# A routed feed-forward stage on one core: four slot-row buffers instead of two, routing tables written later, and the activation turned on VectorE and ScalarE instead of TensorE

## The chip, the cores and the metric

The kernel runs on one core of one Trainium2 chip. Its time is device microseconds of one execution, and the number that stands for a kernel is the median of its runs. The profiled execution is a single one, and the sums of this document are made against it. Names used for the engines: PE is TensorE (PEld its weight loads), DVE is VectorE, ACT is ScalarE, POOL is GpSimd, SP is SyncE, which only issues DMAs here. All data are fp32.

## The reference, cut to what matters

```python
x = x + attn(cond(x, f, f, w, u, c), W_in, b_in, W_gate, b_gate, lam)   # scans and two 256x256 products
x = x + ffn(cond2(x, f, f, w2, u2, c), w_router, wg, wu, wd, sg, su, sd)

def ffn(x, w_router, wg, wu, wd, sg, su, sd):     # 1024 tokens of 256; E=8 experts, I=640, top 2
    scores = sigmoid(x @ w_router.T)
    topk_w, topk_i = top_k(scores, 2);  topk_w /= topk_w.sum(-1)
    gate = silu(einsum('th,eih->tei', x, wg));  up = einsum('th,eih->tei', x, wu)
    out  = einsum('te,teh->th', comb(topk_w, topk_i), einsum('tei,ehi->teh', gate * up, wd))
    sgate, sup = silu(x @ sg), x @ su              # two shared experts see every token
    return out + (sgate * sup) @ sd
```

`cond` is a forward and a backward linear scan over 256 time steps with exponentials around it. The input is 4 batches of 256 tokens by 256 channels.

## The kernel before, in words

**First half (to about 186 us).** A loop over the four batches holds activations transposed, channels on the partitions. DVE does the scans and the gates, ACT the exponentials and tanh, PE the two projections and, one batch behind, the two shared experts: ten chunks of gate and up (`shared_gate_up`), then `shared_down` into the bank `psB`. A chunk from the fifth on waits until DVE has finished the product of the chunk four before it (`shared_act`, L818 and L824), as there are four PSUM banks for them.

After the last batch DVE computes the routing: scores, the best two experts of each token, and a slot number for each of the 2048 (token, expert) rows. With the slot numbers ready (`sb_slot_idx`, L995), POOL scatters the token rows to the DRAM tensor `slots` with 16 indirect DMAs (L465). DVE then goes on with tables: which expert each slot tile uses (`sb_visit_expert_i`, read by PE), the row numbers of second experts (`sb_second_rows`, read by POOL), and the expert of each slot (`sb_slot_expert`). After the tables come the ten `shared_act` of the last batch.

**Second half: the slot tiles.** `slots` is 20 tiles of 128 rows, each row 256 channels and four numbers (first expert, two weights, token). Most tiles belong to one expert. Four are mixed: the upper 64 rows use another expert, whose weights POOL gathers into one of two buffers (`second_weights`, L471, 1.97 MB each). The tiles run in the order `ORDER`; the mixed ones are the 4th, 6th, 10th and 12th. For the tile at position t:

- SP loads it into one of two buffers `sb_slot_rows` (L386 for the first two, L392 for the others). The load of t waits until PE has transposed tile t-2 (`s_xt_done`) and DVE has read its weights (`s_w_done`).
- PE transposes its rows (`slot_x`, L1222), ACT copies them to `sb_slot_x_t` (L666; L680 for the first two).
- PE multiplies with gate and up weights (`gate_up`, L1228, or L1229 and L1230 for the two halves of a mixed tile). Gate comes first, and when it is done ACT takes the Silu (L672) while PE does up. DVE multiplies both (L1058).
- PE transposes the 128x640 product in five blocks (`act_t`, L1254), ACT copies them out of PSUM (L676), PE multiplies with the down weights (`down`, L1228 again, reading `sb_shared_act`).
- DVE applies the slot weight (`weighted`, L1067) into one of four buffers and writes the token numbers; POOL adds the rows to `out` with an indirect DMA (L479), one for a tile and two for a mixed one, each waiting for the one before it.

Nothing is scheduled by a tool: each engine's order is that of the code. PE's, for t from 1 to 19, is transposes of tile t+1, `act_t` of t-1, `gate_up` of t, `down` of t-1. ACT's is copy of the turned product of t-1, copy of tile t+1, Silu of t. DVE's is the slot weights of t, the product of t, then `weighted` of t-1.

## Time and profile before

| | |
|---|---|
| runs | 363.44 us median of 3 (360.45 to 366.21) |
| the profiled execution | 362.34 us, its span 360.4 us, mean granted TensorE clock 0.961 |
| busy | PE 297.7 us (83%), PEld 218.1 (61%), DVE 186.5 (52%), ACT 122.0 (34%), POOL 75.5 (21%) |
| from the first slot matmul (186.20 us) to the end (360.4 us) | 174.2 us |
| DMA | 42.30 MB, mean 117 GB/s |

The span is from the first to the last instruction. "Idle before" names the time an engine stood still ahead of a group of instructions and what ended it. A granted clock of 1.00 is TensorE at 2.4 GHz, and 0.50 is 1.2 GHz. A matmul in fp32 appears as two entries of the trace.

### The profile page before, as it was taken

To read this page: it belongs to the slowest core of one execution; us is meant where nothing else is said; L and a number is where in the kernel's file an instruction comes from. 1 tells how busy PE (TensorE), PEld (TensorE's weight loads), DVE (VectorE), ACT (ScalarE), POOL (GpSimd) and SP (SyncE) were. 2 spreads that over 40 slices of the span, in tenths; PEclk is the share of its full clock that TensorE was granted. 3 is DMA by queue.
4 is the path that set the end of the run, shared out by engine and by line. 5 is a ranking of instruction groups with operands and counts; after the bars stand their busy time and mean duration, and the time that the engine had idled before them with its cause. 6 is when DMAs were issued, how large, how long until landed. Compare 5 with 4: busy or idle time off the path is not lost. (4 is left out here: it accounts for less than half of the span.)

```text
span 360.4 us, 4231 instructions
## 1 busy us (share of the span) xinstructions
PE 297.7 (83%) x1336; PEld 218.1 (61%) x1336; DVE 186.5 (52%) x448; ACT 122.0 (34%) x224; POOL 75.5 (21%) x91
## 2 busy tenths in 40 slices
PE   0363969898989898959992999979699999999980
PEld 0242858776878687748861665445456566677660
DVE  5989889988999899695201021212111322122210
ACT  6043736664666466102020122111112112121210
POOL 5815000000000000047520022214132323311311
PEclk9995899999999999998998799989999999999997
DMA  8999910000000003994258012453633132331121
GB/s 242 440 335 412 429 73 0 0 31 0 0 0 29 1 0 113 382 385 173 96 169 350 1 31 44 98 184 60 230 44 44 31 44 35 56 44 31 15 29 15
DMA packets 14993, 42.30 MB, mean 117 GB/s; under 512 B 1664, under 2 KB 12160, under 8 KB 13184
## 3 DMA queue, kind: packets, MB, share of 16 engines
q1 hardware_dynamic: 10032, 28.80, 22.0%
q0 software_dynamic: 4800, 13.14, 14.9%
q10 hardware_dynamic: 144, 0.14, 0.3%
q8 instruction: 10, 0.16, 0.2%
q14 instruction: 7, 0.06, 0.0%
HBM read 32.96 MB, written 9.12 MB: 117 GB/s over the span
## 5 line engine op out<-in xcount | busy, mean ns | idle before, releaser
L1135 PE MATMUL ps<-sb_x_t,sb_weights 128*128 128x256 f32 x320 | 73.2, 386 | 10.2 <-DVE sb_shared_act L824 10.2
L1228 PE MATMUL ps<-sb_weights,sb_slot_x_t 128*128 x192 | 74.6, 539 | 0.3 <-ACT sb_slot_x_t L680 0.3
L1135 PEld LDWEIGHTS ps<-sb_x_t,sb_weights 128*128 128x128 f32 x320 | 61.2, 194 | 20.4 <-DVE sb_shared_act L824 12.2
L1058 DVE TENSOR_TENSOR sb_shared_act<-sb_shared_act,ps 128x640 f32<-128x640 f32 x20 | 16.4, 822 | 105.3 <-PE ps L1228 88.2
L479 POOL DMA_INDIRECT out<-sb_weighted,sb_slot_token_idx x24 | 37.4, 1557 | 121.3 <-DVE sb_slot_token_idx L1074 64.9
L1228 PEld LDWEIGHTS ps<-sb_weights,sb_slot_x_t 128*128 128x128 f32 x192 | 36.6, 198 | 33.9 <-issue 33.1
L465 POOL DMA_INDIRECT slots<-sb_x_rows,sb_slot_idx x16 | 15.6, 977 | 129.8 <-DVE sb_slot_idx L995 125.2
L1146 PE MATMUL ps<-sb_weights,sb_shared_act 128*128 128x256 f32 x160 | 37.0, 383 | 5.4 <-DVE sb_shared_act L824 5.4
L676 ACT COPY sb_shared_act<-ps 128x640 f32<-128x640 f32 x20 | 13.9, 693 | 74.8 <-PE ps L1254 74.8
L1228 PE MATMUL ps<-sb_weights,sb_shared_act 128*128 x160 | 37.7, 382 | 0.9 <-ACT sb_shared_act L676 0.9
L1146 PEld LDWEIGHTS ps<-sb_weights,sb_shared_act 128*128 128x128 f32 x160 | 29.8, 190 | 11.6 <-DVE sb_shared_act L824 7.8
L1228 PEld LDWEIGHTS ps<-sb_weights,sb_shared_act 128*128 128x128 f32 x160 | 30.0, 190 | 6.5 <-issue 2.7
L672 ACT ACTIVATE sb_shared_act<-ps 128x640 f32<-128x640 f32 x20 | 14.1, 704 | 52.6 <-PE ps L1228 42.1
L1154 PE MATMUL ps<-sb_weights,sb_ident 128*128 128x256 f32 x28 | 11.1, 579 | 23.2 <-DVE sb_weights L765 15.2
L602 ACT ACTIVATE sb_tanh_gate<-ps 128x256 f32<-128x256 f32 x40 | 14.5, 379 | 39.4 <-DVE sb_shared_act L824 25.0
L1067 DVE TENSOR_SCALAR sb_weighted<-ps,sb_slot_weight 128x256 f32<-128x256 f32 x20 | 9.7, 484 | 29.0 <-PE ps L1228 23.3
L1154 PEld LDWEIGHTS ps<-sb_weights,sb_ident 128*128 128x128 f32 x28 | 8.2, 303 | 25.4 <-issue 15.1
L818 DVE SCALAR_TENSOR_TENSOR sb_gate_times_tanh<-sb_tanh_gate,ps 128x256 f32<-128x256 f32 x40 | 16.5, 412 | 5.9 <-ACT sb_tanh_gate L602 5.9
L745 DVE TENSOR_TENSOR_SCAN sb_weights<-sb_weights 128x515 f32<-128x515 f32 x16 | 18.8, 1217 | 0.4
L742 DVE TENSOR_TENSOR_SCAN sb_weights<-sb_weights 128x515 f32<-128x515 f32 x16 | 18.7, 1208 | 0.0
L1229 PE MATMUL ps<-sb_weights,sb_slot_x_t 128*64 x48 | 18.0, 525 | 0.0
L1230 PE MATMUL ps<-sb_weights,sb_slot_x_t 128*64 128x512 f32 (+1 forms) x48 | 18.0, 525 | 0.0
(188 smaller groups left out, 370.0 us busy)
## 6 DMA issues: line engine op xcount, KB each, us to landing
sb_weights<-wall SPq DMA_DIRECT2D x10, 1920.0 KB, 14.3
slots<-sb_zero_row SPq DMA_DIRECT2D x1, 2600.0 KB, 23.9
sb_slot_rows<-slots SPq DMA_DIRECT2D x20, 130.0 KB, 2.2
out<-sb_base_rows SPq DMA_DIRECT2D x4, 256.0 KB, 6.2
sb_weights<-fT SPq DMA_DIRECT2D x1, 768.0 KB, 5.9
sb_weights<-xT SPq DMA_DIRECT2D x1, 768.0 KB, 7.3
out<-sb_weighted,sb_slot_token_idx POOLq DMA_INDIRECT x24, 3.8
sb_weights<-fT SPq DMA_DIRECT2D x1, 256.0 KB, 3.5
```

The lines of the kernel that those rows point to most:

```text
L465: g.indirect_dma_start(slots, bass.IndirectOffsetOnAxis(SLI[:, j:j + 1], axis=0), XR[:, tt, :], None).then_inc(s_rows_done, 16)
L479: g.indirect_dma_start(out, bass.IndirectOffsetOnAxis(TI[:, k:k + 1], axis=0), YB[:, t % NYB, :], None, compute_op=ALU.add).then_inc(s_acc ...
L742: last = v.tensor_tensor_scan(SBK[:, k, ::-1], D[L][:, ::-1], EK[:, k, ::-1], 0.0, ALU.mult, ALU.add)
L745: last = v.tensor_tensor_scan(SF[:, k, :], D[L], EK[:, k, :], 0.0, ALU.mult, ALU.add)
L818: v.scalar_tensor_tensor(TGG[:, c % 2, :], TG[:, c % 2, :], 1.0, PS[:, c % 4, 0:T], ALU.add, ALU.mult).then_inc(s_tgg_done, 1)
L1058: v.tensor_tensor(GA, SG, psGU[p][:, I:2 * I], ALU.mult).then_inc(s_ga_done, 1)
L1135: last = mm(PS[:, c % 4, g * T:(g + 1) * T], WE[:, E + j, a0:a0 + P], X2T[:, hc, :], start=(hc == 0), stop=(hc == CC - 1))
L1146: last = mm(psB[:, tt * C:(tt + 1) * C], ACTS[:, j, ic, tt * P:(tt + 1) * P], WE[:, E + j, a0:a0 + C], start=False, stop=(j + tt + ic == N ...
L1154: mm(PS[:, 0, 0:T], IDENT[:, :], XA[:, 0, 0:T], start=True, stop=True)
L1228: return mm(out_cols, lhsT, wflat[:, bass.ds(e * WCOLS + a0, n)], start=start, stop=stop)
L1229: mm(out_cols[0:HALF, :], lhsT[:, 0:HALF], wflat[:, bass.ds(e * WCOLS + a0, n)], start=start, stop=stop)
L1230: return mm(out_cols[HALF:P, :], lhsT[:, HALF:P], WB[m % 2][:, a0:a0 + n], start=start, stop=stop)
```

## The change

Three things are edited.

1. **Four slot-row buffers.** `sb_slot_rows` has `NXS = 4` places with a semaphore each. The first four tiles are loaded at once, and the load of tile t waits for tile t-4. POOL waits for all four first loads before it starts the gathers of second weights.
2. **Late tables.** The ten `shared_act` of the last batch stand right behind the slot numbers, ahead of the tables of experts.
3. **The activation is turned without PE.** `act_t` is gone from PE and ACT. DVE turns the 128x640 product with one `transpose`, which turns every 32x32 block in place, into `GB` (memory of `w_in`, no longer needed). What remains is to move blocks between groups of 32 partitions: 16 copies of 32 partitions by 5x32 elements, one for each pair (q, r) of a source and a destination group. DVE does six of them and ACT ten. `GAT` has two buffers.

```diff
             v.tensor_tensor(GA, SG, psGU[p][:, I:2 * I], ALU.mult).then_inc(s_ga_done, 1)
+            dve.wait_ge(s_ga_done, t + 1)
+            if t:
+                dve.wait_ge(s_att_done, t)
+                dve.wait_ge(s_atd_done, t)
+            v.transpose(GB, GA).then_inc(s_gb_done, 1)
+            dve.wait_ge(s_gb_done, t + 1)
+            if t >= 2:
+                dve.wait_ge(s_dn_done, t - 1)
+            for q, r in BY_DVE:
+                dst, src = shifted(p, q, r)
+                last = v.tensor_copy(dst, src)
+            last.then_inc(s_atd_done, 1)
...
+        def shift(t, p):
+            act.wait_ge(s_gb_done, t + 1)
+            if t >= 2:
+                act.wait_ge(s_dn_done, t - 1)
+            for q, r in BY_ACT:
+                dst, src = shifted(p, q, r)
+                last = a.copy(dst, src)
+            last.then_inc(s_att_done, 1)
...
+    def shifted(p, q, r):
+        src = GB[q * QUAD:(q + 1) * QUAD, :].rearrange("p (i r j) -> p i r j", r=NQ, j=QUAD)[:, :, r, :]
+        dst = GAT[p][r * QUAD:(r + 1) * QUAD, :].rearrange("p (i q j) -> p i q j", q=NQ, j=QUAD)[:, :, q, :]
+        return dst, src
+    BY_DVE = [(q, q) for q in range(NQ)] + [(0, 1), (1, 0)]
+    BY_ACT = [(q, r) for q in range(NQ) for r in range(NQ) if (q, r) not in BY_DVE]
...
-        def act_t(t):
-            pe.wait_ge(s_ga_done, t + 1)
-            for ic in range(IC):
-                last = nc.tensor.transpose(psA[:, ic * P:(ic + 1) * P], GA[:, ic * P:(ic + 1) * P], IDENT[:, :])
-            last.then_inc(s_at_done, 1)
...
         def down(t, p):
             pe.wait_ge(s_att_done, t + 1)
+            pe.wait_ge(s_atd_done, t + 1)
...
-        for t in range(2, NTILES):
-            sp.wait_ge(s_xt_done, t - 1)
-            sp.wait_ge(s_w_done, t - 1)
-            sp.dma_start(XS[:, t % 2, :], tiles[:, ORDER[t], :]).then_inc(xs[t % 2], 16)
+        for t in range(NXS, NTILES):
+            sp.wait_ge(s_xt_done, t - NXS + 1)
+            sp.wait_ge(s_w_done, t - NXS + 1)
+            sp.dma_start(XS[:, t % NXS, :], tiles[:, ORDER[t], :]).then_inc(s_xs[t % NXS], 16)
```

How the order moves, at three places. **VectorE, right behind the slot numbers**; before (the tables go on for some twenty more rows, and the shared products follow them):

```order
L995 CAST sb_slot_idx<-sb_slot_f 128x16
L997 TENSOR_TENSOR sb_compare_odd<-sb_iota_visits,sb_full_and_odd_up_to 128x64
L999 TENSOR_SCALAR sb_full_and_odd_up_to<-sb_full_and_odd_up_to,sb_mixed_visits 128x8
L1000 TENSOR_SCALAR sb_is_mixed<-sb_iota_visits,sb_mixed_visits 128x4
L1002 TENSOR_TENSOR sb_compare<-sb_iota_visits,sb_full_and_odd_up_to 128x160
```

and now, where ten pairs of the second and third row stand ahead of the first table:

```order
L1009 CAST sb_slot_idx<-sb_slot_f 128x16
L832 SCALAR_TENSOR_TENSOR sb_gate_times_tanh<-sb_tanh_gate,ps 128x256
L838 TENSOR_TENSOR sb_shared_act<-sb_gate_times_tanh,ps 128x256
L832 SCALAR_TENSOR_TENSOR sb_gate_times_tanh<-sb_tanh_gate,ps 128x256
L838 TENSOR_TENSOR sb_shared_act<-sb_gate_times_tanh,ps 128x256
...
L1014 TENSOR_TENSOR sb_compare_odd<-sb_iota_visits,sb_full_and_odd_up_to 128x64
```

The shared products have passed the tables, and the slot numbers stand where they stood.

**ScalarE, one slot tile in the loop**; before, and then now:

```order
L672 ACTIVATE sb_shared_act<-ps 128x640
L676 COPY sb_shared_act<-ps 128x640
L666 COPY sb_slot_x_t<-ps 128x256
L672 ACTIVATE sb_shared_act<-ps 128x640
```

```order
L681 ACTIVATE sb_shared_act<-ps 128x640
L689 COPY sb_shared_act<-sb_w_in 32x5x32 x10
L675 COPY sb_slot_x_t<-ps 128x256
L681 ACTIVATE sb_shared_act<-ps 128x640
```

Ten narrow copies stand in the place of one wide one, between the Silu of one tile and that of the next.

**VectorE, one slot tile in the loop**; before, and then now:

```order
L1047 TENSOR_SCALAR sb_slot_weight_tmp<-sb_slot_rows,sb_slot_expert 128x1
L1049 COPY sb_slot_token<-sb_slot_rows 128x1
L1051 TENSOR_TENSOR sb_slot_weight<-sb_slot_weight_tmp,sb_slot_rows 128x1
L1058 TENSOR_TENSOR sb_shared_act<-sb_shared_act,ps 128x640
L1067 TENSOR_SCALAR sb_weighted<-ps,sb_slot_weight 128x256
L1074 CAST sb_slot_token_idx<-sb_slot_token 128x1
```

```order
L1060 TENSOR_SCALAR sb_slot_weight_tmp<-sb_slot_rows,sb_slot_expert 128x1
L1062 COPY sb_slot_token<-sb_slot_rows 128x1
L1064 TENSOR_TENSOR sb_slot_weight<-sb_slot_weight_tmp,sb_slot_rows 128x1
L1071 TENSOR_TENSOR sb_shared_act<-sb_shared_act,ps 128x640
L1076 STREAM_TRANSPOSE sb_w_in<-sb_shared_act 128x640
L1082 COPY sb_shared_act<-sb_w_in 32x5x32 x6
L1092 TENSOR_SCALAR sb_weighted<-ps,sb_slot_weight 128x256
L1099 CAST sb_slot_token_idx<-sb_slot_token 128x1
```

The transpose and six copies stand between the product of tile t and the weighting of tile t-1.

## Rows read from the trace of the kernel before

**Rows 1.** Timeline of PE, one slot tile: start us, us, engine, line, operation, names.
```profile
207.47 0.38 PE L1222 MATMUL ps<-sb_ident,sb_slot_rows 128*128 128x128 f32 x2
207.69 0.71 PE L1254 MATMUL ps<-sb_ident,sb_shared_act 128*128 128x128 f32 x5
208.23 4.46 PE L1228 MATMUL ps<-sb_weights,sb_slot_x_t 128*128 x12
212.53 2.32 PE L1228 MATMUL ps<-sb_weights,sb_shared_act 128*128 x10
214.69 0.38 PE L1222 MATMUL ps<-sb_ident,sb_slot_rows 128*128 128x128 f32 x2
```

**Rows 2.** Waits of PE in the slot stage: us in total, times, longest us.
```profile
PE ps L1222 <- DMA sb_slot_rows<-slots: 12.1, 3, 7.1
```

**Rows 3.** Windows: stretch, its length, busy by engine (count), then PEclk, DMA share, GB/s.
```profile
197.85:205.31 7.46, 7.46 (x19) 4.38 (x20) 0.00 (x0) 1.63 (x3) 0.00 (x0) 0.68 0.00 1
239.71:246.60 6.89, 6.89 (x19) 3.76 (x19) 0.00 (x0) 1.67 (x3) 2.79 (x2) 0.75 0.21 36
290.00:340.00 50.00, 50.00 (x208) 32.80 (x207) 11.75 (x41) 11.70 (x21) 12.39 (x8) 1.00 0.26 39
```

**Rows 4.** The first stall: timelines of PE and POOL, and line L392's loads.
```profile
183.68 0.98 POOL L471 DMA_INDIRECT sb_weights<-wall,sb_second_rows  x1 [6.18 <-PE ps L1146]
197.85 0.66 PE L1222 MATMUL ps<-sb_ident,sb_slot_rows 128*128 128x128 f32 x2 [7.09 <-DMA sb_slot_rows<-slots]
...
L392 SPq DMA_DIRECT2D sb_slot_rows<-slots x18: 319/320/396, 187.4 to 326.7; - x18
DMA to landing us min/median/max: 2.0/2.2/10.2
```

**Rows 5.** Two later stalls: timeline of PE, and a piece of the chain that ended last.
```profile
239.71 0.44 PE L1222 MATMUL ps<-sb_ident,sb_slot_rows 128*128 128x128 f32 x2 [2.19 <-DMA sb_slot_rows<-slots]
250.31 8.80 DMA sb_slot_rows<-slots
259.15 0.44 PE L1222 MATMUL ps<-sb_ident,sb_slot_rows 128*128 128x128 f32 x2 [2.80 <-DMA sb_slot_rows<-slots]
```

**Rows 6.** Around the tables: timelines of DVE and PE.
```profile
156.91 0.22 DVE L997 TENSOR_TENSOR sb_compare_odd<-sb_iota_visits,sb_full_and_odd_up_to 128x64 f32<-128x64 f32 x1
162.11 12.10 PE L1135 MATMUL ps<-sb_x_t,sb_weights 128*128 128x256 f32 x48 [3.97 <-DVE sb_shared_act L824]
181.17 0.28 DVE L1047 TENSOR_SCALAR sb_slot_weight_tmp<-sb_slot_rows,sb_slot_expert 128x1 f32<-128x1 f32 x1 [5.64 <-DMA sb_slot_rows<-slots]
185.27 0.60 PE L1202 MATMUL ps<-sb_ident,sb_slot_rows 128*128 128x128 f32 x4
186.20 4.56 PE L1228 MATMUL ps<-sb_weights,sb_slot_x_t 128*128 x12 [0.33 <-ACT sb_slot_x_t L680]
```

**Rows 7.** Timelines and single lines of ACT and DVE, for the added work.
```profile
204.65 0.70 ACT L672 ACTIVATE sb_shared_act<-ps 128x640 f32<-128x640 f32 x1 [4.07 <-PE ps L1228]
205.57 0.82 DVE L1058 TENSOR_TENSOR sb_shared_act<-sb_shared_act,ps 128x640 f32<-128x640 f32 x1 [13.50 <-PE ps L1228]
185.69 0.65 ACT L680 COPY sb_slot_x_t<-ps 128x256 f32<-128x256 f32 x2 [11.06 <-PE ps L1202]
L680 ACT COPY sb_slot_x_t<-ps 128x256 f32<-128x256 f32 x2 | 0.6, 376 | 11.1 <-PE ps L1202 11.1
L648 ACT ACTIVATE sb_scores<-sb_neg_logits x1: 257/257/257, 147.5 to 147.5; 128x64 f32<-128x64 f32 x1
L1030 DVE COPY sb_slot_expert<-sb_mixed_expert x2: 155/267/379, 159.2 to 159.4; 64x4 f32<-64x4 f32 x2
```

**Rows 8.** The end: timeline of PE, and one of POOL's additions that waited for the one before.
```profile
344.82 2.32 PE L1228 MATMUL ps<-sb_weights,sb_shared_act 128*128 x10
348.57 2.42 PE L1228 MATMUL ps<-sb_weights,sb_shared_act 128*128 x10 [0.88 <-ACT sb_shared_act L676]
269.34 1.55 POOL L479 DMA_INDIRECT out<-sb_weighted,sb_slot_token_idx  x1 [2.95 <-DMA out<-sb_weighted,sb_slot_token_idx]
```

More of the change, by code:

```diff
@@ L51 @@
 NYB = 4
+QUAD = 32
+NQ = P // QUAD
+NXS = 4
 SEG = T + 1
@@ L176, in build @@
     s_rows_done = sem("rows_done")
-    s_xs_a = sem("xs_a")
-    s_xs_b = sem("xs_b")
+    s_xs = [sem("slot_rows_%d" % i) for i in range(NXS)]
     s_xt_done = sem("xt_done")
@@ L184, in build @@
     s_ga_done = sem("ga_done")
[L185 removed]
+    s_gb_done = sem("act_blocks")
+    s_atd_done = sem("act_shifted_dve")
     s_att_done = sem("att_done")
@@ L324, in build @@
     GA = carve(dead, used2, I)
-    GAT = carve(dead, used2, I)
+    GAT = [carve(dead, used2, I) for _ in range(2)]
+    GB = WIN[:, :, :, :].rearrange("p g c n -> p (g c n)")[:, 0:I]
     YB = sb("weighted", [P, NYB, C])
@@ L483, in _ @@
         pool.wait_ge(s_down_done, B)
-        pool.wait_ge(s_xs_a, 16)
-        pool.wait_ge(s_xs_b, 16)
+        for i in range(NXS):
+            pool.wait_ge(s_xs[i], 16)
         for m in range(2):
@@ L681, in _ @@
         base_rows(B - 1, B)
-        silu(0, 0, True)
+        silu(0, 0)
         for t in range(1, NTILES):
-            act_t(t - 1)
+            shift(t - 1, (t - 1) % 2)
             if t + 1 < NTILES:
                 slot_x(t + 1, (t + 1) % 2)
-            silu(t, t % 2, False)
-        act_t(NTILES - 1)
+            silu(t, t % 2)
+        shift(NTILES - 1, (NTILES - 1) % 2)
     @block.vector
@@ L995, in _ @@
         v.tensor_copy(SLI[:, :], SLF[:, :]).then_inc(s_sl_done, 1)
+        for c in range(NSH * IC):
+            shared_act(M, c)
         v.tensor_tensor(CMO[:, :, :], IOJ[:, 0:E, :], CFO[:, 1, :].unsqueeze(1).to_broadcast([P, E, E]),
@@ L1037, in _, with weights @@
             k += 1 + (ORDER[t] < NMIX)
-        for c in range(NSH * IC):
-            shared_act(M, c)
-        xs = (s_xs_a, s_xs_b)
-        def weights(t, p):
-            j = ORDER[t]
-            dve.wait_ge(xs[p], 16 * (t // 2 + 1))
-            v.tensor_scalar(WM[:, t:t + 1], XS[:, p, C:C + 1], EJV[:, j:j + 1], XS[:, p, C + 2:C + 3], ALU.is_equal,
+        def weights(t):
+            i, j = t % NXS, ORDER[t]
+            dve.wait_ge(s_xs[i], 16 * (t // NXS + 1))
+            v.tensor_scalar(WM[:, t:t + 1], XS[:, i, C:C + 1], EJV[:, j:j + 1], XS[:, i, C + 2:C + 3], ALU.is_equal,
                             ALU.mult).then_inc(s_w0_done, 1)
-            v.tensor_copy(TK[:, t:t + 1], XS[:, p, C + 3:C + 4]).then_inc(s_tk_done, 1)
+            v.tensor_copy(TK[:, t:t + 1], XS[:, i, C + 3:C + 4]).then_inc(s_tk_done, 1)
             dve.wait_ge(s_w0_done, t + 1)
-            v.tensor_tensor(WT[:, t:t + 1], WM[:, t:t + 1], XS[:, p, C + 1:C + 2], ALU.add).then_inc(s_w_done, 1)
+            v.tensor_tensor(WT[:, t:t + 1], WM[:, t:t + 1], XS[:, i, C + 1:C + 2], ALU.add).then_inc(s_w_done, 1)
         def gate_up(t, p):
@@ L1077, in _ @@
         for t in range(NTILES):
-            weights(t, t % 2)
+            weights(t)
             gate_up(t, t % 2)
@@ L1218, in slot_x @@
         def slot_x(t, p):
-            pe.wait_ge(xs[p], 16 * (t // 2 + 1))
+            pe.wait_ge(s_xs[t % NXS], 16 * (t // NXS + 1))
             pe.wait_ge(s_xst_done, t)
             for cc in range(CC):
-                last = nc.tensor.transpose(psX[:, cc * P:(cc + 1) * P], XS[:, p, cc * P:(cc + 1) * P], IDENT[:, :])
+                last = nc.tensor.transpose(psX[:, cc * P:(cc + 1) * P], XS[:, t % NXS, cc * P:(cc + 1) * P], IDENT[:, :])
             last.then_inc(s_xt_done, 1)
@@ L1259, in down @@
             pe.wait_ge(s_att_done, t + 1)
+            pe.wait_ge(s_atd_done, t + 1)
             for ic in range(IC):
-                last = both(psGU[p][:, GU:GU + C], GAT[:, ic * P:(ic + 1) * P], e, DOWN + ic * C, C, m,
+                last = both(psGU[p][:, GU:GU + C], GAT[p][:, ic * P:(ic + 1) * P], e, DOWN + ic * C, C, m,
                             (ic == 0, ic == IC - 1))
```

26 lines of the change are left out of this document (8 added, 18 removed).

## The prediction, made before the change was run

> **What bounds the kernel now.** I read the busy shares and the clock by slices first, then the timeline of PE by stages, then PE's waits, then what each wait stood behind. PE is busy 83% of the span, and in the second half it is the bound: from 290 to 340 us it is busy for all 50 us at a granted clock of 1.00 [rows 3]. One plain slot tile there costs PE 7.22 us, from 207.47 to 214.69 [rows 1]: 0.22 for the transposes of the next tile's rows, 0.54 for `act_t` (207.69 to 208.23), 4.30 for gate and up, 2.16 for down. ACT and DVE are busy under a quarter of that stretch.
>
> What is not matmul time lies in few places. PE waited for slot rows three times, 12.1 us in all [rows 2]: 7.09 us ending at 197.85 [rows 4], 2.19 at 239.71 and 2.80 at 259.15 [rows 5]. Behind the first two PE ran slower: mean clock 0.68 over 7.46 us and 0.75 over 6.89 us [rows 3], which is 7.46 x 0.32 = 2.4 us and 6.89 x 0.25 = 1.7 us more. The loads were late because they shared the DMA engines with gathers of second weights. The load for tile 2 could only be issued at 187.4, behind two gathers begun at 183.68, and took up to 10.2 us where the median is 2.2 [rows 4]. A load issued at 250.31 took 8.80 us in the same way [rows 5]. In the first half PE stood 3.97 us until 162.11, because DVE wrote tables from 156.91 on ahead of the shared products [rows 6]; the 48 matmul entries after it took 12.10 us, where ten of the same size are spaced 2.16 us [rows 1], so 48 should be over in 10.5: 1.6 us more.
>
> **The change part by part.**
>
> *Late tables.* The first shared product moves to 156.95, so PE's fifth chunk (due at 158.1, which is 162.11 - 3.97) waits no more. PE would gain 4.0 + 1.6 = 5.6 us and be at the slot-row transposes at 185.27 - 5.6 = 179.7. But the first slot rows land only at 181.2 [rows 6], and their scatter and load are not touched. So the transposes start at 181.2 and the first gate matmul, 0.93 us later as now (185.27 to 186.20), at 182.15: **4.05 us gained**. The tables, some 4 us on DVE, now come after the last shared product, near 170 us, and are needed by PE and POOL from 181 on: no cost. PE now idles 1.5 us ahead of the transposes. If the clock falls there, the price is that of the second stall, 1.7 us; after 2.19 us idle it fell, after 2.80 us it did not show [rows 3, 5]. I leave it out of the sum and in the range.
>
> *Four buffers.* Tiles 0 to 3 load from 179 us, ahead of the gathers, which now wait for them (182.5, against 183.68). Tiles 2 and 3 are there when PE asks, at 186.5 and 193. The load of tile 4 goes out near 183.5, behind both gathers. If the last of that traffic lands as long after the gathers' start as now (197.6 - 183.7 = 13.9 us), that is 196.4, and PE asks at 200. Every later load is asked for three tiles (20 us) ahead, against a longest landing of 10.2 us [rows 4]. So all three waits go with their clock: 7.09 + 2.4 + 2.19 + 1.7 + 2.80 = **16.2 us gained**.
>
> *The turn.* PE loses `act_t` in 19 iterations: 19 x 0.54 = **10.3 us gained**, if `down` then finds its input. A plain tile would take 7.22 - 0.54 = 6.68 us. What must fit in it:
>
> Prices. An ACT copy of 32x160 is in no row. An element costs (0.70 - 0.376) / (640 - 256) = 0.84 ns, and 64 elements from SBUF took 0.257 us, so 160 take 0.257 + 96 x 0.84 ns = 0.33 us; that is the upper end, with no overlap. Two copies of 256 in a row took 0.65 us where one takes 0.376, so the second adds 0.27; 96 elements fewer make 0.19 us, the lower end [rows 7]. I take 0.26, between two rows about as near: ten are 2.6 us (1.9 to 3.3). The DVE transpose of 640 elements: nearest is the product of the same size, 0.82 us [rows 7]; it reads fewer operands but turns blocks, so 0.7 to twice as much, 1.64, and I take 0.82. A DVE quarter copy: the copies of 64x4 took 0.155 and 0.379 us [rows 7]; I take 0.25, six are 1.5 us (0.9 to 2.3). No reason gives any of these a gain.
>
> ACT's round, from one Silu to the next: 0.92 from the start of Silu to that of the product (204.65 to 205.57), product 0.82, transpose 0.82, hand-overs 0.1, ten copies 2.6, the tile copy 0.3: 5.6 us, against 6.68. At both upper ends it is 0.92 + 0.82 + 1.64 + 0.1 + 3.3 + 0.3 = 7.1, which would add 0.4 x 19 = 8 us. DVE's: `weighted` of t-1 now stands behind transpose and copies, done 0.26 (205.57 [rows 7] against 205.31 [rows 3]) + 0.82 + 0.82 + 0.1 + 1.5 + 0.6 = 4.1 us after the up matmuls. PE needs its bank again 2.16 + 0.22 + 3.44 = 5.8 us after them (5.7 at the upper ends, just in time). `down` needs the copies 6.68 us after them and has them after 0.26 + 0.82 + 0.82 + 0.1 + 2.6 = 4.6. So PE stays the bound, by about 1 us a tile.
>
> The covers have two gaps. `down` of tile 0 has no `down` ahead of it: PE asks 4.5 us after the up matmuls (0.22 + 4.30) and the copies end after 4.6 to 5.3, so I take a wait of 0.3 us. The last tile has no `gate_up` behind it: the down matmuls started 3.75 us after the last up matmul (348.57 against 344.82, where the `down` behind it began [rows 8]). They now start about 4.75 after: 1.0 us lost (0.3 to 2.6).
>
> The additions of POOL follow each other at 1.55 + 2.95 = 4.5 us [rows 8]; 24 of them are 108 us, and two stretched by a gather to some 9 us, as the load at 250.31 was [rows 5], make 117, against 20 x 6.68 = 134. Laid out tile by tile, the backlog is deepest behind the two early mixed tiles, and as there are four result buffers, a tile needs the addition of the tile four before it, which ends some 12 us ahead at the closest (tile 9). No cost.
>
> A rule of the Trainium skill speaks against this part. VectorE: DVE Perf Modes, "The TRN2 errata — SBUF-src ops pay a fixed extra latency per instruction", says that many small tiles pay a latency each where one large tile pays it once, and gives ScalarE 224 cycles plus one per element. By it a quarter copy is an estimated 0.32 us, as in the upper end above, and ten of them 3.2 us, so the result would be 0.6 us later than mine, all of it in the tail.
>
> **Sum.** 4.05 + 16.2 + 10.3 - 0.3 - 1.0 = 29.3 us. The profiled execution took 362.34 us (span 360.4), 1.1 us under the median of the runs, so the forecast is **333.0 us**, its span 331.
>
> **The rivals.**
>
> 1. *The turn becomes the loop's bound.* If copies or transpose cost more than my upper ends, or hand-overs add up, ACT's round passes 6.68 us and PE waits in `down` or for the Silu every tile. For it: 16 small instructions in a chain of three engines and a slack of 1 us. Against: both prices at their upper ends give 7.1. At a round of 7.5 us the time is 333 + 0.8 x 19 = 348.
>
> 2. *A slot load still comes late.* Tile 4 is behind 3.9 MB of gathers and has 3.6 us in hand. If it lands past 200, PE waits and its clock falls: about 5 us, 338. For it: the landing of 10.2 us. Against: the gathers begin earlier than before and the need comes later.
>
> 3. *The late tables gain nothing*, because something else than the tables held PE up before 181 us, so that the transposes start where they did: 333 + 4 = 337. Against: PE's wait names the shared product [rows 6].
>
> 4. *Slower than before.* A copy to another group of partitions may have a fixed cost of its own: of two equal 64x4 copies on DVE the dearer took 0.224 us more [rows 7]. If ACT pays that and more on each of its ten crossing copies, its round is 5.6 + 10 x (c - 0.26). It overtakes PE at c = 0.37, eats all the gains at c = 0.26 + (6.68 - 5.6)/10 + 29.3/(19 x 10) = 0.52, and is 2% slower from c = 0.57 on; at 0.65 us the time is 333 + 19 x (9.5 - 6.68) = 387. No row of ACT with so few elements is above 0.33.
>
> **How the numbers follow.** Forecast 0.68, its own range 329 to 337 (clock at the start +1.7, tail +1.6, run-to-run spread of about 3 either way as in the three runs before). Rival 1 has 0.13, rival 2 has 0.09, rival 3 has 0.06, rival 4 has 0.04. The range of 328 to 345 holds the forecast, rivals 2 and 3, and a round of up to 7.3 us, which is half of rival 1; that leaves out somewhat under 0.2. About 2% (7 us) is what a measurement can tell from no change. Faster by more needs under 356: the forecast, rivals 2 and 3 and most of rival 1, 0.92. Within 2%: the rest of rival 1 and the lower part of rival 4, 0.05. Slower: 0.03.
>
> **What the new profile would show.** Right: PE's first slot gate matmul at 182; no wait of PE for slot rows in the slot stage; a plain tile every 6.68 us at clock 1.00; ten ACT copies inside 1.9 to 3.3 us; the last `down` 4.4 to 5.5 us after the last up matmul. Wrong: PE waiting for a copy or for Silu in every tile (rival 1 or 4, told apart by the mean duration of the copies), a wait for slot rows near 200 us (rival 2), or a start at 186 (rival 3).

## The result: 340.3 us, 6% faster, in the range but 7 us above the forecast

| | before | changed |
|---|---|---|
| median of four runs each | 361.94 us (360.22 to 366.21) | 340.26 us (335.47, 340.08, 340.44, 340.58) |
| ratio, 95% interval | | 0.9372 (0.9228 to 0.9516) |
| profiled execution | 362.34 us, span 360.4, clock 0.961 | 340.44 us, span 338.7, clock 0.957 |

The kernel is faster, and 340.3 lies in the range of 328 to 345, though outside the range of 329 to 337 that the prediction gave its own forecast. The sum promised 29.3 us of the profiled execution and 21.9 came. The 7.4 us that are missing are what this part is about. The runs of the changed kernel come in steps, near 335, 337 and 340 us, and the ratios leave out runs more than 1.5% above their kernel's fastest.

**Where the gain came.** The waits of PE from 140 us on, in the changed kernel (what waited and for what, us in total, times, longest):

```profile
PE ps L1252 <- ACT sb_shared_act L689: 3.9, 2, 3.1
PE ps L1171 <- DVE sb_shared_act L838: 1.8, 2, 1.2
PE ps L1227 <- DMA sb_slot_rows<-slots: 1.7, 1, 1.7
PE ps L1252 <- ACT sb_slot_x_t L694: 0.7, 1, 0.7
```

The list is whole. The wait of the slot loop's transposes for slot rows, 12.1 us in [rows 2], is gone, and so is the one of 3.97 us for the tables [rows 6]. What is left of slot rows (L1227) is the wait for the very first tile, which the prediction had put at 1.5 us. The loop itself, one plain tile and the window over sixteen tiles (timeline of PE; window: its length, busy by engine, PEclk, DMA share, GB/s):

```profile
302.77 0.38 PE L1246 MATMUL ps<-sb_ident,sb_slot_rows 128*128 128x128 f32 x2
302.99 4.46 PE L1252 MATMUL ps<-sb_weights,sb_slot_x_t 128*128 x12
307.29 2.32 PE L1252 MATMUL ps<-sb_weights,sb_shared_act 128*128 x10
309.44 0.38 PE L1246 MATMUL ps<-sb_ident,sb_slot_rows 128*128 128x128 f32 x2
...
200.00:309.40 109.40, 109.40 (x473) 64.70 (x472) 67.90 (x214) 68.69 (x193) 33.15 (x22) 1.00 0.38 78
```

From 302.77 to 309.44 are 6.67 us, and the forecast was 7.22 - 0.54 = 6.68 us [rows 1]. PE is busy in all of the 109.4 us, at full clock. ACT's share of this window is 63% and DVE's 62%.

**Where it did not come.** The start of the slot tiles (timeline of PE, three cuts) and four windows:

```profile
144.34 0.70 PE L1171 MATMUL ps<-sb_weights,sb_shared_act 128*128 128x256 f32 x2 [1.25 <-DVE sb_shared_act L838]
145.60 1.22 PE L1171 MATMUL ps<-sb_weights,sb_shared_act 128*128 128x256 f32 x2 [0.56 <-DVE sb_shared_act L838]
146.61 1.06 PE L1132 MATMUL ps<-sb_ident,sb_x_t 128*128 128x128 f32 x4
...
184.66 0.82 PE L1227 MATMUL ps<-sb_ident,sb_slot_rows 128*128 128x128 f32 x4 [1.71 <-DMA sb_slot_rows<-slots]
186.22 6.25 PE L1252 MATMUL ps<-sb_weights,sb_slot_x_t 128*128 x12 [0.74 <-ACT sb_slot_x_t L694]
192.31 0.38 PE L1246 MATMUL ps<-sb_ident,sb_slot_rows 128*128 128x128 f32 x2
...
197.79 2.42 PE L1252 MATMUL ps<-sb_weights,sb_shared_act 128*128 x10 [0.80 <-ACT sb_shared_act L689]
...
320.42 2.32 PE L1252 MATMUL ps<-sb_weights,sb_shared_act 128*128 x10
325.88 4.07 PE L1252 MATMUL ps<-sb_weights,sb_shared_act 128*128 x10 [3.15 <-ACT sb_shared_act L689]
...
146.60:149.00 2.40, 2.40 (x13) 2.39 (x12) 0.00 (x0) 0.00 (x0) 0.00 (x0) 0.50 0.93 288
149.00:152.90 3.90, 3.90 (x11) 3.22 (x12) 3.19 (x30) 0.26 (x1) 0.00 (x0) 0.56 0.97 390
186.20:192.30 6.10, 6.08 (x12) 2.93 (x13) 0.00 (x0) 2.12 (x3) 1.93 (x2) 0.72 0.81 255
325.00:339.00 14.00, 4.07 (x10) 2.77 (x10) 0.55 (x2) 0.71 (x3) 2.92 (x2) 0.68 0.18 19
```

Five terms, each against the forecast:

1. The first slot gate matmul starts at 186.22 and not at 182.15: **4.07 us**. The root lies 40 us earlier. PE ran at half clock (0.50, 0.56) from about 146.6 to 152.9 us, behind two short waits, and computed the router's inputs there. The slot numbers were ready at 160.06 instead of 156.83 (L1009, before L995), and the slot rows' transposes began at 184.66 instead of 181.2. The other 0.6 us lie between these transposes and the gate matmuls: 1.56 us where 0.93 was read [rows 6].
2. Gate and up of the first tile take 6.09 us from 186.22 to 192.31, where the same matmuls take 4.39 at full clock (183.41 to 187.80 in the second profile of the changed kernel, below): **1.7 us** at a mean clock of 0.72.
3. The first `down` waits 0.80 and not 0.3 us: **0.5 us**.
4. The last `down` starts 325.88 - 320.42 = 5.46 us after the last up matmuls, not 4.75: **0.7 us**.
5. It then runs at half clock, 4.07 us instead of 2.42: **1.65 us**.

That is 8.6 us. Some 1.3 came back. POOL's last addition used to start 1.62 us after the last `down` ended, held up by the addition before it (352.61 against 348.57 + 2.42); now 0.86 us (330.81 against 325.88 + 4.07), while the stretch from there to the end is 0.1 us longer, and this gives 0.65. The rest is 0.4 us in the loop and 0.2 between span and device time. 8.6 - 1.25 = 7.35 us, the 7.4 that are missing.

**The new work.** ACT's copies (a single line over all 20 tiles), then the timelines of DVE and ACT in one tile:

```profile
L689 ACT COPY sb_shared_act<-sb_w_in x200: 320/322/324, 194.3 to 325.4; 32x160 f32<-32x160 f32 x100
...
299.95 0.70 ACT L681 ACTIVATE sb_shared_act<-ps 128x640 f32<-128x640 f32 x1 [0.30 <-PE ps L1252]
300.87 0.82 DVE L1071 TENSOR_TENSOR sb_shared_act<-sb_shared_act,ps 128x640 f32<-128x640 f32 x1 [2.42 <-PE ps L1252]
301.72 0.84 DVE L1076 STREAM_TRANSPOSE sb_w_in<-sb_shared_act 128x640 f32<-128x640 f32 x1
302.60 1.56 DVE L1082 COPY sb_shared_act<-sb_w_in 32x160 f32<-32x160 f32 x6
302.60 3.32 ACT L689 COPY sb_shared_act<-sb_w_in 32x160 f32<-32x160 f32 x10 [1.95 <-DVE sb_w_in L1076]
...
306.62 0.70 ACT L681 ACTIVATE sb_shared_act<-ps 128x640 f32<-128x640 f32 x1 [0.31 <-PE ps L1252]
```

The turn (product, block transpose and copies) ends 305.92 - 299.95 = 6.0 us after the Silu began, and only the tile's copy stands between it and the next Silu, which then idles 0.31 us. Nothing of it reaches PE in the loop.

### The profile page after: what moved, and what is told of

Read it like the earlier page. It is cut to its first block, busy times and chain, and to the rows that moved or that the text cites. A ratio compares the mean times of both kernels' runs of the same rounds, so it can differ in the third digit from the quotient of the medians.

```text
span 338.7 us, 4425 instructions
## 1 busy us (share of the span) xinstructions
PE 288.3 (85%) x1236; PEld 209.2 (62%) x1236; DVE 234.6 (69%) x588; ACT 174.1 (51%) x404; POOL 75.6 (22%) x91
## 4 chain that ended last, share of the span: by engine, by line
PE 45%; DVE 25%; issue 9%; POOL 8%; ACT 8%; DMA 2%; DVEq 0%; ACTq 0%; POOLq 0%
PE ps L1252 30%; PE ps L1253 8%; POOL slots L475 4%; DVE sb_weights L756 4%; DVE sb_weights L759 4%; PE ps L1160 3%; DVE sb_weights L768 2%; ACT sb_shared_act L689 2%; PE ps L1171 2%; DVE sb_gate_times_tanh L832 1%; PE ps L1246 1%; DVE sb_weights L789 1%; DVE sb_weights L773 1%; ACT L560 1%; ACT sb_z_first L562 1%
## 5 line engine op out<-in xcount | busy, mean ns | idle before, releaser
L689 ACT COPY sb_shared_act<-sb_w_in 32x160 f32<-32x160 f32 x200 | 64.4, 322 | 41.1 <-DVE sb_w_in L1076 36.8
L1252 PE MATMUL ps<-sb_weights,sb_slot_x_t 128*128 x192 | 73.2, 532 | 0.7 <-ACT sb_slot_x_t L694 0.7
L1252 PEld LDWEIGHTS ps<-sb_weights,sb_slot_x_t 128*128 128x128 f32 x192 | 35.9, 193 | 33.5 <-issue 32.7
L1252 PE MATMUL ps<-sb_weights,sb_shared_act 128*128 x160 | 39.4, 395 | 3.9 <-ACT sb_shared_act L689 3.9
L1171 PE MATMUL ps<-sb_weights,sb_shared_act 128*128 128x256 f32 x160 | 39.2, 399 | 4.2 <-DVE sb_shared_act L838 4.2
L1171 PEld LDWEIGHTS ps<-sb_weights,sb_shared_act 128*128 128x128 f32 x160 | 31.3, 200 | 10.8 <-DVE sb_shared_act L838 6.6
L1252 PEld LDWEIGHTS ps<-sb_weights,sb_shared_act 128*128 128x128 f32 x160 | 30.9, 196 | 10.5 <-issue 6.3
L1082 DVE COPY sb_shared_act<-sb_w_in 32x160 f32<-32x160 f32 x120 | 31.1, 259 | 2.0
L1179 PE MATMUL ps<-sb_weights,sb_ident 128*128 128x256 f32 x28 | 10.4, 550 | 23.1 <-DVE sb_weights L779 15.0
```

What stands on the lines that cost most here:

```text
L689: last = a.copy(dst, src)
L1082: last = v.tensor_copy(dst, src)
L1171: last = mm(psB[:, tt * C:(tt + 1) * C], ACTS[:, j, ic, tt * P:(tt + 1) * P], WE[:, E + j, a0:a0 + C], start=False, stop=(j + tt + ic == N ...
L1179: mm(PS[:, 0, 0:T], IDENT[:, :], XA[:, 0, 0:T], start=True, stop=True)
L1252: return mm(out_cols, lhsT, wflat[:, bass.ds(e * WCOLS + a0, n)], start=start, stop=stop)
```

## The experiments

Theory A: the terms above are what is missing. The three edits do what the sum says, and the rest is ACT's copies (3.33 us for ten instead of 2.6), which show at the first and the last `down`, and a clock that falls behind short waits. Theory B: one of the edits is worth less than its term (the late tables nothing, rival 3; the ring less, as the gathers only move; the turn less, as small copies hold somebody up).

The runs below are from three chips. The kernel before, run beside each set, had medians of 363.03, 363.01 and 362.88 us, so their times can be set side by side.

### One edit undone at a time

**The tables early again.**
```diff
-        for c in range(NSH * IC):
-            shared_act(M, c)
         ... the tables
+        for c in range(NSH * IC):
+            shared_act(M, c)
```


> The changed kernel (340.3 us) with its second edit undone: the routing tables stand again ahead of the ten shared products. Theory A (PE waits about 4 us for the first shared product and is then later than the slot rows): PE waits again near 158 to 165 us, the first slot gate matmul comes 2.3 to 4 us later than in the changed kernel, time 342.5 to 344.5. Rival (the slot rows were the bound all along, so the edit gives nothing): the same start, 340.

Measured: 340.56 us median of four (337.87 to 340.59), ratio 0.9379 (0.9314 to 0.9445), the same as the changed kernel's. The profile, timeline of PE:

```profile
162.18 13.27 PE L1158 MATMUL ps<-sb_x_t,sb_weights 128*128 128x256 f32 x48 [3.97 <-DVE sb_shared_act L838]
...
187.43 4.56 PE L1250 MATMUL ps<-sb_weights,sb_slot_x_t 128*128 x12 [0.33 <-ACT sb_slot_x_t L694]
```

The wait for the tables is back to the hundredth. In this execution the clock did not fall near 146 us, and still the first gate matmul comes at 187.43. In the undisturbed profile of the changed kernel (below) it comes at 183.41, 4.0 us earlier; 1.2 of these are the 48 entries behind the wait, which took 12.10 us in [rows 6] and 13.27 here. Against the profile of before (186.20) the gain at this place is 2.8 us. In the device time it shows only where the lowest runs are compared: 337.87 against 335.47 and 334.92, which is 2.4 to 3.0 us. The expected 342.5 to 344.5 us were missed, and between medians the edit is worth nothing or 1.7 us (340.56 against 340.26 and 338.86). In the two profiles near 340 the first gate matmul comes only 1.2 us earlier with late tables (186.22 against 187.43), and gate and up of that tile take 6.09 us there against 4.40 here, which eats it. So the reason that rival 3 gave fell, as PE did wait for the tables, but in the executions near 340 us its size came. A likely account, which no run shows by itself: with early tables PE comes to the slot rows at 186.5, later than they land, so a delay of some 3 us in the slot numbers would not be felt; the changed kernel feels it, and loses up to 5 us in more than half of its runs.

**Two buffers again.** `NXS = 4` became `NXS = 2`, with all else as changed.

> The changed kernel with two slot-row buffers, the first edit undone. Theory A: three stalls of PE on slot rows come back with the low clock behind two of them, 12 us + 4 us, time 354 to 358. Rival (the shorter tile or the new order hides part of them, or the stalls move to another wait): under 350.

Measured: 357.74 us median of ten (354.49 to 362.55), ratio 0.9845 (0.9804 to 0.9886). Waits of PE, then its timeline at the first stall:

```profile
PE ps L1246 <- DMA sb_slot_rows<-slots: 12.8, 3, 8.2
...
196.01 0.66 PE L1246 MATMUL ps<-sb_ident,sb_slot_rows 128*128 128x128 f32 x2 [8.17 <-DMA sb_slot_rows<-slots]
196.82 7.36 PE L1252 MATMUL ps<-sb_weights,sb_slot_x_t 128*128 x12
```

All three stalls of [rows 2, 4, 5] are back, 12.8 us of waiting, and behind the first one 12 gate and up entries take 7.36 us instead of 4.46. Between the medians lie 17.5 to 18.9 us, between the lowest runs (354.49 against 335.47 and 334.92) 19.0 to 19.6, and 19.4 between this profile (354.90) and the one of 335.48 below, whose clock did not fall near 146 us either. So the ring is worth more than its term of 16.2. It is the largest part of the gain.

**The turn on PE again**, with the other two edits kept.
```diff
-            v.transpose(GB, GA).then_inc(s_gb_done, 1)
         ... and DVE's and ACT's quarter copies
+            for ic in range(IC):
+                last = nc.tensor.transpose(psA[:, ic * P:(ic + 1) * P], GA[:, ic * P:(ic + 1) * P], IDENT[:, :])
+            a.copy(GAT[0], psA).then_inc(s_att_done, 1)
```


> The changed kernel with the activation turned on PE again (five transposes, one ScalarE copy), four buffers and late tables kept. Theory A: 19 x 0.54 = 10.3 us more in the loop, but the last tile's down starts 3.75 us after its up matmuls instead of 5.46, at full clock (1.7 + 1.6 us back) and the first down waits 0.5 us less: 340.3 + 6.5 = 347, the plain tile 7.22 us. Rival (the turn gives nothing net): 340.

Measured: 343.77 us median of four (343.39 to 346.71), ratio 0.9515 (0.9443 to 0.9586). The end, timeline of PE:

```profile
330.51 2.42 PE L1238 MATMUL ps<-sb_weights,sb_shared_act 128*128 x10 [0.88 <-ACT sb_shared_act L688]
```

A plain tile takes 7.22 us again, and the last `down` comes 3.75 us after the last up matmuls (326.76), at full clock, as in [rows 8]. The lowest runs are 343.39 against 335.47 and 334.92: the turn is worth 7.9 to 8.5 us. By its own terms, corrected for what was measured in the lower of the two profiles, it should be 10.3 - 0.8 (first `down`) - 1.7 (last one later) - 1.3 (its clock) + 0.65 (last addition) = 7.2; and with the turn on PE the first `act_t` waits 0.77 us (until 189.23), which makes 7.9. The expected 347 was too high by 3 us, as it started from 340.3. Between medians it is only 3.5 to 4.9 us, since the changed kernel's runs at 340 count in its median.

### How near the turn is to the bound

**All sixteen copies on ACT**: `BY_DVE = []`.

> The changed kernel with all sixteen quarter copies on ScalarE. Theory A (the loop has a ScalarE round of 0.92 + 0.82 + 0.85 + 0.06 + n x 0.333 + 0.37 us beside PE's 6.68, and the longer one sets the tile): n = 16 gives 8.35 us a tile, 18 x 1.67 + 2.0 in the tail = 32 more, time 372. Rival (PE stays the bound because only down waits, with another tile in between): 342 to 345.

Measured: 365.65 us median of ten (362.75 to 368.82), ratio 1.0073 (1.0029 to 1.0117): the whole gain is gone. Timelines of ACT and PE:

```profile
300.16 0.71 ACT L680 ACTIVATE sb_shared_act<-ps 128x640 f32<-128x640 f32 x1
302.64 5.32 ACT L688 COPY sb_shared_act<-sb_w_in 32x160 f32<-32x160 f32 x16 [1.77 <-DVE sb_w_in L1074]
308.25 0.71 ACT L680 ACTIVATE sb_shared_act<-ps 128x640 f32<-128x640 f32 x1
308.12 2.42 PE L1243 MATMUL ps<-sb_weights,sb_shared_act 128*128 x10 [1.15 <-ACT sb_shared_act L688]
```

Sixteen copies take 5.32 us, 0.333 each, and the round from one Silu to the next 308.25 - 300.16 = 8.09 us. PE now waits 1.15 us ahead of `down` in a plain tile. This is rival 1 made real: the model of the round holds (a bound that adds per tile once it passes PE's 6.68 us). Its size was 0.26 us too high, in part since a Silu that starts late is followed by the product sooner (0.75 us after its start instead of 0.92); and 18 times 0.26, 4.7 us, is most of the distance from the expected 372.

**Nine on DVE, seven on ACT** (three more pairs in `BY_DVE`).

> The changed kernel with nine quarter copies on VectorE and seven on ScalarE in place of six and ten. Theory A (ScalarE's 3.33 us of copies is the last step ahead of down, at 0.333 us each against 0.26 on VectorE): 7 x 0.333 = 2.3 and 9 x 0.26 = 2.3 us, PE's wait ahead of the last down falls from 3.14 to 2.1 us, that ahead of the first down from 0.80 to nothing, 1.8 us in all, lowest run 333.7 against 334.9 to 335.5. The plain tile stays at 6.68 us. Rival (VectorE's round gets too long, its weighting of the tile before comes after PE needs the bank, 5.8 us behind the up matmuls): PE waits in every tile, 337 or more.

Measured: 337.85 us median of six (335.86 to 339.82), ratio 0.930 (0.9251 to 0.935); the profiled run took 339.82. The end, timelines of PE and POOL:

```profile
325.09 2.42 PE L1252 MATMUL ps<-sb_weights,sb_shared_act 128*128 x10 [2.29 <-DVE sb_shared_act L1082]
330.19 1.55 POOL L489 DMA_INDIRECT out<-sb_weighted,sb_slot_token_idx  x1 [2.97 <-issue]
```

On PE it is as expected: the last `down` waits 2.29 us instead of 3.15 and runs at full clock, and the first one does not wait at all. In the time it is not: 333.7 was expected, and the lowest of six is 335.86, no better than the unedited kernel's 334.92. The trace shows where a part went. POOL's last addition is held up by the one before it again (325.68, 4.51 us earlier): it starts 2.68 us after the last `down` ended, where the changed kernel's started 0.86 us after, and that costs 1.8 us. From the first gate matmul to the end this profile takes 338.1 - 187.12 = 151.0 us, and that of the changed kernel at 340.44, with the same falls of the clock, 338.7 - 186.22 = 152.5. So the split is worth 1.5 us there; the spread between runs is larger, and their times do not show it.

### The falls of the clock

**The changed kernel again, unedited**, six runs.

> The changed kernel once more, unedited, to see how its runs spread. Theory B (of the 7.4 us that the profiled run lacks against the forecast, about 5 are stretches of half clock that come in some executions only, at the router's transposes near 147 us and at the first slot matmuls near 186): most runs fall on a few levels between 335 and 341, with a lower mean clock where they are longer. Rival (the slot stage is 5 us longer than thought in every run): all runs at 340 to 341.

Measured: 338.86 us median (334.92, 335.48, 337.37, 340.35, 340.49, 340.56), ratio 0.925 (0.9171 to 0.9328). The profiled execution was the one of 335.48 us (timeline of PE, windows):

```profile
109.72 4.53 PE L1171 MATMUL ps<-sb_weights,sb_shared_act 128*128 128x256 f32 x12 [0.56 <-DVE sb_shared_act L838]
...
145.70 0.70 PE L1171 MATMUL ps<-sb_weights,sb_shared_act 128*128 128x256 f32 x2 [0.56 <-DVE sb_shared_act L838]
146.24 0.60 PE L1132 MATMUL ps<-sb_ident,sb_x_t 128*128 128x128 f32 x4
...
181.81 0.85 PE L1227 MATMUL ps<-sb_ident,sb_slot_rows 128*128 128x128 f32 x4 [1.67 <-DMA sb_slot_rows<-slots]
183.41 4.56 PE L1252 MATMUL ps<-sb_weights,sb_slot_x_t 128*128 x12 [0.74 <-ACT sb_slot_x_t L694]
...
321.38 3.70 PE L1252 MATMUL ps<-sb_weights,sb_shared_act 128*128 x10 [3.14 <-ACT sb_shared_act L689]
...
144.00:152.00 8.00, 6.85 (x36) 5.54 (x37) 5.42 (x38) 1.68 (x4) 0.00 (x0) 1.00 0.98 396
181.50:188.00 6.50, 5.45 (x18) 2.94 (x19) 0.47 (x3) 3.23 (x5) 1.94 (x2) 1.00 0.71 189
```

This is the most telling pair of the study. The same program waits the same 1.25 (ending at 144.44) and 0.56 us at the same place, and here the clock stays at 1.00: the router's transposes take 0.60 instead of 1.06 us, the slot rows' transposes begin 2.85 us earlier, and gate and up take 4.56 instead of 6.25. 2.8 + 1.7 + 0.37 in the tail are 4.9 us, and the two executions lie 340.44 - 335.48 = 4.96 apart. So 2.8 us of term 1 and all of term 2 are not in every execution; the tail's fall is in both.

What differs ahead of it lies 35 us earlier. The loop over batches has the same pair of waits (1.25 and 0.56 us) near 109 us, and in this execution the clock fell behind that pair: the first line above takes 4.53 us. In the execution of 340.44 us it did not (timeline of PE):

```profile
109.78 2.86 PE L1171 MATMUL ps<-sb_weights,sb_shared_act 128*128 128x256 f32 x12 [0.56 <-DVE sb_shared_act L838]
```

Over 110 to 115 us the granted clock is 0.66 in the first and 1.00 in the second. The fall costs nothing there, as PE comes to the later waits within 0.1 us of the other (144.44 and 144.34). Of the fourteen profiles of this study seven have this earlier fall, and none of them has the one near 146 us; of the other seven, three have it.

**Four more matmuls ahead of the slot stage.** PE already ran six without a use there; now ten, so that it does not idle before the first slot rows.
```diff
-        for _ in range(6):
+        for _ in range(10):
             mm(PS[:, 0, 0:T], IDENT[:, :], X2T[:, 0, :], start=True, stop=True)
```


> The changed kernel with ten in place of six filler matmuls ahead of the first slot transposes, 1.7 us more of PE work in the 1.7 us in which PE waited for slot rows. Theory B (the idle ahead of the first slot matmuls is what lowers the clock there in some runs): the first twelve gate and up matmul entries take 4.6 us in the profile, the median falls by 0.5 to 2 us, the lowest stays at 335.5. Rival (that clock has another cause, or the filler itself delays the rows' transposes): the same median, or up to 0.5 us more.

Measured: 335.48 us median of six (334.95 to 335.61, and one of 339.86), ratio 0.9253 (0.9194 to 0.9312). PE is busy until the slot rows are there (181.65) and the first gate matmul starts at 183.24, against 183.41. The lowest run is where it was. The median fell by 3.4 us, more than the 0.5 to 2 expected, because one run of six is near 340 where the unedited kernel has three of six. The filler does nothing for an execution whose clock does not fall; whether it keeps one from falling, six runs of each do not show, and this profile has the earlier fall near 109 us.

**Seven matmuls in the last wait**, ahead of the last `down`.
```diff
+        for _ in range(7):
+            mm(psB[:, 0:T], IDENT[:, :], ONES[:, :], start=True, stop=True)
         down(NTILES - 1, (NTILES - 1) % 2)
```


> The changed kernel with seven filler matmuls (3.0 us) between the up matmuls of the last tile and its down, in the wait for the turned activation. Theory B: the last down runs at full clock, 2.4 us in place of 4.07, and the time falls by 1.6 us in every run. Rival (the filler's end delays down, or the clock falls all the same): no change.

Measured: 334.23 us median of six (333.97 to 334.33 in four, 337.6, 339.2), ratio 0.9219 (0.9159 to 0.9278). Timeline of PE:

```profile
317.81 3.19 PE L1294 MATMUL ps<-sb_ones,sb_ident 128*128 128x256 f32 x14
321.11 2.42 PE L1252 MATMUL ps<-sb_weights,sb_shared_act 128*128 x10
```

The last `down` takes 2.42 us and not 3.70 or 4.07. The lowest run falls from 334.92 to 333.97. Term 5 is confirmed: the clock fell because PE stood still ahead of the last `down`, and matmuls without a use in that wait bring 1.0 us between lowest runs and 1.4 between profiles (335.48 and 334.09), a little under the 1.6 expected.

**Four matmuls in the two short waits before the router's transposes.**
```diff
+                            for _ in range(warm.get(j * IC + ic, 0)):
+                                mm(PS[:, 2, 0:T], IDENT[:, :], ONES[:, :], start=True, stop=True)
                             pe.wait_ge(s_act_done, m * (NSH * IC) + (j * IC + ic + 1))
...
-        shared_down(B - 2, range(1, NSH), range(1))
+        shared_down(B - 2, range(1, NSH), range(1), {NSH * IC - 2: 3, NSH * IC - 1: 1})
```


> The changed kernel with four filler matmuls (three and one) in the two short waits of PE, 1.25 and 0.56 us, ahead of the transposes for the router near 146 us. Theory B (half clock near 147 us in some runs follows these waits and delays the slot numbers by up to 3 us): no half clock there, the runs at 338 and above become rarer and the median falls by up to 2 us. Rival (what lowers the clock there has its cause earlier than those waits): the spread and the median of the unedited kernel, plus up to 0.3 us for the filler.

Measured: 337.17 us median of six (335.44 to 337.71), ratio 0.9272 (0.9225 to 0.9319). None of the six is near 340, but four of them are near 337, and the median is 1.7 us lower, which is inside what was expected. Its profile has the earlier fall near 109 us, so it does not show what the fillers do in an execution without it.

### Fewer buffers, and all together

**Three buffers**: `NXS = 3`.

> The changed kernel with three slot-row buffers in place of four. Theory A (a load has to be asked for longer ahead than its worst landing, 10.2 us, and two tiles ahead is 13.4 us): all stalls on slot rows stay away but perhaps one: the load of tile 3 now goes out near 184 behind the gathers, lands by 196.4 at the latest and is wanted at 195.5, so 0 to 1 us, lowest run 335 to 336.5. Rival (the fourth buffer is what carries the gain): 340 and more at the lowest, with a wait of several us for slot rows.

Measured: 337.18 us median of four (335.51, 335.74, 338.63, 340.58), ratio 0.9277 (0.9212 to 0.9343). Its waits are those of four buffers: none for slot rows in the slot loop, and the lowest run is 0.6 us above that of four. The longest landing of a slot load was 8.4 us, and a load is asked for two tiles, 13.4 us, ahead. The fourth buffer brings nothing that four runs show; the gain of the ring is in the third.

**Combined**: ten fillers ahead of the slot stage, fillers in the two short waits, copies split 9 to 7, and the last tile turned by PE as before the change.
```diff
+        pe.wait_ge(s_ga_done, NTILES)
+        for ic in range(IC):
+            last = nc.tensor.transpose(psA[:, ic * P:(ic + 1) * P], GA[:, ic * P:(ic + 1) * P], IDENT[:, :])
+        last.then_inc(s_at_done, 1)
         down(NTILES - 1, (NTILES - 1) % 2)
```


> The changed kernel with ten fillers ahead of the slot transposes, the four fillers ahead of the router's transposes, nine and seven quarter copies, and the last tile alone turned on PE as before the change. Theory: the first down does not wait (0.8 us less), the last down starts 3.75 us after its up matmuls in place of 5.46 and runs at full clock (1.7 + 1.3 to 1.6 less): most runs at 331.5, none near 340. Rival (fillers and the special tile cost what they save): 335.

Measured: 332.81 us median of six (332.20 to 332.89), ratio 0.9168 (0.9127 to 0.9209). All of its waits of PE from 125 us on, and its end:

```profile
PE ps L1166 <- DVE sb_shared_act L842: 1.6, 1, 1.6
PE ps L1260 <- ACT sb_shared_act L706: 0.9, 1, 0.9
PE ps L1260 <- ACT sb_slot_x_t L696: 0.7, 1, 0.7
...
317.63 0.71 PE L1303 MATMUL ps<-sb_ident,sb_shared_act 128*128 128x128 f32 x5
319.22 2.42 PE L1260 MATMUL ps<-sb_weights,sb_shared_act 128*128 x10 [0.88 <-ACT sb_shared_act L706]
```

The tail is the old one: the last `down` starts 3.75 us after the last up matmuls (315.47), at full clock, while the loop keeps its 6.7 us a tile. This version beats both kernels: 7.5 us under the changed one's first median, 6.1 under its second, and 2.7 lowest run against lowest (332.20 and 334.92). It is 1.3 us above the 331.5 expected; of this, 0.8 is POOL's last addition, which the one before it holds up until 1.68 us after the last `down` ended (323.32 against 319.22 + 2.42). It also has the smallest spread of all, 0.7 us over six runs.

**The same without the fillers in the short waits.**

> As the combined version, without the four fillers ahead of the router's transposes. Theory B (those fillers keep the clock up near 147 us): the same lowest run, and one or more of the runs some 5 us above it. Rival (they do nothing): the same spread as the combined version.

Measured: 332.71 us median of six, ratio 0.9201 (0.9146 to 0.9256). Four runs lie between 332.45 and 332.78 and two at 335.51 and 336.05, which is 3 us more, the size of the delay that a fall near 146 us makes (2.85). With these fillers (the combined version and the one that has them alone) no run of twelve lies more than 2.3 us over the lowest of its kernel. Of the unedited kernel's ten runs six lie 5 us over it (340.08 to 340.58). That speaks for the two short waits as the place where the clock is lost, but six runs of each are not a proof, and the profile of this version, without fillers there and without the fall near 109 us, kept its clock near 146 us all the same.

## Why the prediction was right or wrong, point by point

- **The whole: the mechanism of the slot loop was right, the forecast 7 us too low, and that the range held was in part luck.** Its own range of 329 to 337 missed 340.3. The wider range reached to 345 for rivals 1 and 2, and neither came; what filled the distance was a delay of the slot rows, with a fall of the clock as its root, and a tail that was priced too low. In the execution of 335.48 us the forecast is 2.5 us too low and inside its own range. Of the signs named for being right, the loop at 6.68 us and the waits for slot rows gone came; the first gate matmul came at 186.22 (183.41 in the other profile) and not at 182, which was the sign of rival 3.
- **The three stalls gone (16.2 us): right.** No slot load was late (the longest landing is 7.5 us), and undoing the edit costs 17.5 to 18.9 us between medians. Rival 2 fell.
- **A plain tile in 6.68 us: right**, and with it most of the turn's 10.3 us.
- **The late tables (4.05 us): the right mechanism, the size too large.** In the execution of 335.48 us 2.8 us came: the slot rows were there at 181.8, not 181.2 (in that execution all of PE's work ran 0.4 us later from 144 us on), and the gate matmuls began 1.60 us behind the start of the transposes, not 0.93. That second step, "0.93 us later as now", was read where PE came late to its data; now PE takes the rows as they land, ACT's two copies follow the last of them, and PE waits 0.74 us for them instead of 0.33. In the execution of 340.44 us nothing was left (186.22 against 186.20). The step that failed there is "their scatter and load are not touched". The edit does not touch them, but their start hangs on PE's clock at 146 us, and the execution that I read had lost nothing there. Once PE no longer waits for the tables, every microsecond of that chain counts.
- **"If the clock falls there ... I leave it out of the sum": wrong.** It cost the 1.7 us that were named in the execution of 340.44 us, and nothing in that of 335.48. It was in the range and should have had a chance of its own.
- **Price of ACT's quarter copy: wrong.** I took 0.26 us from between two rows and it is 0.333, my upper end. Two copies of 256 elements in a row from PSUM, of which the second adds 0.27 us [rows 7], were the wrong neighbour; the activation that reads SBUF, 0.257 us for 64 elements in the same rows, was the right one. Ten copies are 3.33 us and not 2.6, which is terms 3 and 4, 0.5 + 0.7 us. VectorE: DVE Perf Modes, "The TRN2 errata — SBUF-src ops pay a fixed extra latency per instruction", in the Trainium skill gave the estimate of 0.32 us in the prediction, and the trace agrees (322 ns each). The same section of the Trainium skill says that many small tiles pay the latency each, and ten copies in 3.32 us agree with that.
- **DVE's transpose and copies: right.** 0.845 us against 0.82, and 1.56 us for six against 1.5.
- **"1.0 us lost" in the tail: mis-sized.** It is 1.7 from the later start plus 1.65 for a `down` at half clock, and 0.65 came back as the last addition no longer waits, a term that the sum did not have. The prediction counted the copies and forgot that a wait of 3.15 us on PE has a second price, though [rows 3] showed it twice.
- **Rival 1** did not happen, but by less than thought: a round of 8.09 us with sixteen copies makes 8.09 - 6 x 0.333 = 6.1 with ten, 0.6 us under PE's 6.68, not 1.1. Two more copies on ACT would have reached it. **Rival 4** did not: no copy costs more for crossing between groups of partitions. With all sixteen copies on ACT, of which four stay in their group and twelve cross, all 320 lie between 320 and 326 ns.

What stays open: what decides in which executions the clock falls near 146 us. The three profiled executions near 340 us with late tables (the changed kernel, three buffers, 9 to 7) all show both that fall and the one at the first gate and up (6.25, 6.26, 6.26 us); the ones near 335 show neither, with the same waits just ahead. The fall at 186 us stands behind the one at 146 in every profile that has it, 40 us apart, so neither the waits nor their length alone explain it. An earlier fall near 109 us was never followed by the one near 146, but its absence does not decide it either (three of seven). No profile caught a run near 337 us. The kernel before has these two short waits too, and did not fall in its profile.

## What to carry to other kernels

When work is taken off the bounding engine and given to a chain of others, price the chain twice: per iteration against the bound, where it may cost nothing, and once at each end of the loop, where it has no cover and where the bounding engine's wait also costs it its clock. The last iteration can keep the old way: here that, with seven copies instead of ten on ACT and matmuls without a use in three waits, gave 6 to 7.5 us more between medians, and 2.7 between lowest runs. A tail that is shortened meets the next limit, here POOL's additions at 4.5 us each. And before a term is written from one execution, ask what upstream of it would have to stay the same, for a removed wait exposes what it used to absorb.
